# Non-local attention with a cosine transform: the query image split before its patches are taken, paired columns, and one fp32 values matmul a block

**Trace summary.** One profiled execution on the slowest core, in us unless ns is written; L12 is line 12 of the kernel. 1 busy time (PEld: TensorE's weight loads), 2 busy tenths in 40 slices (PEclk: granted clock), 3 DMA queues, 4 the chain that ended last, 5 costly groups with the idle time before them and its releaser, 6 DMA issues.

```text
span 248.6 us, 3974 instructions
## 1 busy us (share of the span) xinstructions
PE 191.4 (77%) x1328; PEld 173.5 (70%) x1328; DVE 159.4 (64%) x327; ACT 129.9 (52%) x255; POOL 119.1 (48%) x110
## 2 busy tenths in 40 slices
PE   0198447653987498699998899999977899992484
PEld 0155446442776397599998899999867699991382
DVE  5956666328576857577765676676968763768602
ACT  5464334874577474776777767657354333230110
POOL 3546060039475766329994745599255970000000
PEclk9997559977799979999999999999999999999555
DMA  5671344370333420202231000003111100002602
GB/s 146 149 126 37 54 74 73 69 198 6 95 75 63 80 52 0 44 3 79 66 94 50 0 0 3 0 1 80 19 47 50 47 3 0 3 0 49 95 3 48
DMA packets 13316, 12.91 MB, mean 52 GB/s; under 512 B 8784, under 2 KB 10896, under 8 KB 12976
## 3 DMA queue, kind: packets, MB, share of 16 engines
q1 hardware_dynamic: 12896, 12.14, 23.4%
q10 hardware_dynamic: 400, 0.52, 0.7%
HBM read 3.91 MB, written 1.18 MB: 20 GB/s over the span
## 4 chain that ended last, share of the span: by engine, by line
PE 44%; DVE 25%; issue 10%; ACT 9%; SPq 8%; DMA 2%; DVEq 0%; POOL 0%; ACTq 0%; POOLq 0%
PE zt L788 13%; PE yt L805 9%; PE ps L768 6%; DVE negm L1255 4%; SPq L408 4%; DVE yl L1270 4%; PE pm L826 3%; SPq L414 3%; PE ps L788 3%; DVE bnst L1075 3%; DVE x L1106 3%; DVE v L1286 3%; ACT nt L989 2%; PE pm L816 2%; ACT yh L1005 2%
## 5 line engine op out<-in xcount | busy, mean ns | idle before, releaser
L591 POOL TENSOR_TENSOR nt<-nt 128x599 f32<-128x599 f32 (+1 forms) x54 | 72.7, 1347 | 60.7 <-ACT nt L997 54.2
L788 PE MATMUL zt<-ident,nt 128*125 128x128 f32 (+1 forms) x468 | 60.6, 276 | 0.1
L788 PEld LDWEIGHTS zt<-ident,nt 128*125 128x125 f32 (+1 forms) x468 | 58.1, 179 | 0.8 <-POOL nt L591 0.3
L1270 DVE TENSOR_TENSOR yl<-zt,yh 125x384 fp32r<-125x384 f32 (+1 forms) x52 | 29.0, 557 | 23.8 <-ACT yh L1005 12.2
L989 ACT ACTIVATE nt<-ps,negm 128x576 f32<-128x576 f32 x32 | 23.7, 742 | 36.0 <-DVE negm L1255 36.0
L997 ACT ACTIVATE nt<-nt,rps 128x599 f32<-128x599 f32 x36 | 28.7, 798 | 19.7 <-DVE rps L1262 19.5
L1005 ACT ACTIVATE yh<-zt 125x384 fp32r<-125x384 f32 (+1 forms) x52 | 25.0, 482 | 12.4 <-PE zt L788 12.2
L805 PE MATMUL yt<-yh,kh 125*128 125x384 f32 (+1 forms) x60 | 24.5, 409 | 7.4 <-DVE yl L1270 7.4
L1286 DVE SCALAR_TENSOR_TENSOR v<-yt,v 32x384 f32<-32x384 f32 (+3 forms) x48 | 26.3, 547 | 2.4 <-PE yt L805 0.9
L768 PE MATMUL ps<-wh,mh 128*128 128x288 f32 x64 | 16.8, 345 | 13.5 <-DVE wr L1251 7.0
L1255 DVE TENSOR_REDUCE negm<-ps 128x1 f32<-128x576 f32 x32 | 24.0, 749 | 4.1 <-PE ps L768 4.0
(11 more groups left out here) (159 smaller groups left out, 355.5 us busy)
## 6 DMA issues: line engine op xcount, KB each, us to landing
nt<-nt SPq DMA_DIRECT2D x12, 285.2 KB, 3.0
x3f<-x SPq DMA_DIRECT2D x6, 288.0 KB, 4.5
vim<-mimg SPq DMA_DIRECT2D x24, 72.0 KB, 2.5
v<-mimg SPq DMA_DIRECT2D x33, 24.0 KB, 1.9
v<-x SPq DMA_DIRECT2D x2, 288.0 KB, 6.8
vim<-mimg SPq DMA_DIRECT2D x12, 48.0 KB, 2.2
x_copy<-v SPq DMA_DIRECT2D x2, 288.0 KB, 2.8
xr<-x_copy SPq DMA_DIRECT2D x4, 144.0 KB, 3.1
```

The costliest lines, as they stand in the source:

```text
L591: pool.tensor_tensor(nt[:, dst, (to + 1) * KP + 1:(to + 1) * KP + 1 + n], nt[:, one, (row1 + 1) * KP + 1:(row1 + 1) * KP + 1 + n], nt[:, o ...
L788: last = nc.tensor.matmul(turned(sums_bank(m), n, col, JW), keys_at(tile, r + dr, n, shift), ident[:, :], start=at == 0, stop=at == len(wo ...
L1270: nc.vector.tensor_tensor(yl[0:n, blk, :].rearrange("p (h j) -> p h j", j=W), turned(sums_bank(m), n), F(yh[0:n, blk, :]).rearrange("p (h ...
```

**Timings so far.**

| what | value |
|---|---|
| the profiled execution | 250.64 us, span 248.6 us |
| granted TensorE clock, mean | 0.9 of full speed |
| busy: PE, DVE, ACT, POOL | 191.4, 159.4, 129.9, 119.1 us |
| POOL row sums, L591 | 54 of 1347 ns |
| POOL low parts of the queries, L581 and L585 | 12 of 1103 ns and 12 of 1016 ns |
| DVE low parts of the sums, L1270 | 52 of 557 ns |
| ACT high parts of the sums, L1005 | 52 of 482 ns |
| DVE additions of taps, L1286 | 48 of 547 ns |
| DVE maxima, L1255 | 32 of 749 ns |
| TensorE's busy share, 140 to 170 us and 170 to 200 us | 29.93 and 26.14 of 30 us |

**Reference program.**

```python
xn = _gn(x)                                            # group norm
embed_w  = prelu(conv1x1(xn, Wa, ba), aa)
match_in = prelu(conv1x1(xn, W1, b1), a1)              # 16 channels, 48x48: the queries
raw_w = extract_patches(embed_w, 6, 2)
ref = prelu(conv1x1(mean2x2(xn), W2, b2), a2)          # 24x24: the keys
w = extract_patches(ref, 3, 1); wn = w / max(norm(w), EPS)
xp = extract_patches(match_in, 3, 1)                   # 144 values for each of 2304 queries
yi = softmax(10 * einsum('blc,bqc->blq', wn, xp), axis=1)   # over 576 keys
yt = transposed_conv(yi, raw_w)                        # stride 2, 6x6 patches
yd = conv3x3(yt, Wd, stride=2) + bd
x = x + yd / 6
out = x + dct(dct(_gn(x), rows), columns)
```

**Change tried.** The match image is computed as 16 high and 16 low channels side by side, row group by row group, before any patch is copied; the patch copies then go straight into the fp32r operands in three groups of chunks, and the split of each chunk disappears. The stationary operand of a score takes every third query. GpSimd adds two pairs of columns for each chunk, and a transpose block has six transposes. The turned sums are copied once, by ScalarE (two blocks) or VectorE (three), and multiplied with the values in one fp32 matmul a block. Even and odd taps are added on 64 partitions in two instructions a chunk and joined at the end of each image. The embedding is fp32 from the quarters of x instead of split from three copies of it. The turning of the first chunk begins at step 11 instead of 9. The diff, cut to its core:

```diff
+BEGIN = 11
...
+GP = JW + 2
+PLANE = ROWS * GP
...
+GROUPS = [(0, 1), (1, 3), (3, NCH)]
+GROUP_OF = [0, 1, 1, 2, 2, 2]
...
-    ("conv1", 1, 8, 6, 1.5), ("squares", 1, 1, 8, 1), ("xh", 0, 2, 9, 3), ("xl", 0, 2, 11, 3), ("bias_a", 0, 1, 11, 1),
+    ("conv1", 1, 8, 6, 1.5), ("squares", 1, 1, 8, 1), ("match", 1, 8, 9, 1.5), ("bias_a", 0, 1, 11, 1),
...
+        def turned(bank, rows, column):
+
+            wrap, plane = divmod(column, TPC)
+            return strided(bank[0:rows, :], PLANE * plane + 1 + wrap, (GP, ROWS), (1, JW))
+
+        def planes(bank, rows):
+
+            return strided(bank[0:rows, :], 1, (PLANE, TPC), (GP, ROWS), (1, JW))
...
             def match_patches(b):
 
-                sp.wait_ge(s_const, 6)
                 sp.wait_ge(s_mimg[b], 1)
-                for t in range(NCH):
+                pitch = mimg.shape[1]
+                for g, (t0, t1) in enumerate(GROUPS):
                     if b:
-                        sp.wait_ge(s_split, NCH * (b - 1) + t + 1)
-                    im2col(mimg, 1 + CHUNK * t, CHUNK, CHUNK, vim, v2 if b or t else None, slice(CHUNK * t, CHUNK * (t + 1)), s_mim[t])
+                        sp.wait_ge(s_sc, TPC * (NCH * (b - 1) + t1))
+                    cols, size = slice(CHUNK * t0, CHUNK * t1), CHUNK * (t1 - t0)
+                    for low, dst, done in ((0, vh, s_vh[g]), (CR, vl, s_vl[g])):
+                        for k, (dx, n) in enumerate(SHIFTS):
+                            src = F(mimg[32 * k + low:32 * k + low + CR, 1 + CHUNK * t0 + dx:1 + CHUNK * t0 + dx + size])
+                            src = bass.AP(src.tensor, src.offset, [[pitch, CR], [CHUNK, n], [1, size]])
+                            sp.dma_start(F(dst[3 * CR * k:3 * CR * k + n * CR, cols]), src).then_inc(done, 16)
+                    if b or g:
+                        at = 1 + CHUNK * (t0 + 2) + SHIFTS[2][0]
+                        for n, low in enumerate((0, 0, CR)):
+                            sp.dma_start(F(vr[CR * n:CR * (n + 1), cols]),
+                                         F(mimg[64 + low:64 + low + CR, at:at + size])).then_inc(s_vr[g], 16)
...
-            def query_low(b, i):
-
-                g = NCH * b + i
-                k = g % 2
-                pool.wait_ge(s_splith, 2 * g + 1)
-                link(pool.tensor_tensor(by_column_group(ml[:, k, :]), in_column_groups(vim[:, :], i),
-                                        F(by_column_group(mh[:, k, :])), ALU.subtract))
-                pool.wait_ge(s_splith, 2 * g + 2)
-                low = by_column_group(mr[32:48, k, :])
-                pool.tensor_tensor(low, in_column_groups(v2[32:48, :], i), F(low), ALU.subtract).then_inc(s_split, 1)
-                pool.wait_ge(s_split, g + 1)
+            def pair(k, which):
+
+                if k >= 2:
+                    pool.wait_ge(s_zt, KB * (k - 1))
+                place, dr = place_of(k)
+                at = (dr + 1) * KP + 1
+                dst = nt[:, COLS + 2 * (k % 2) + which, :]
+                if which == 0:
+                    ins = pool.tensor_tensor(dst[:, at - 1:at + KP * HL], nt[:, place, at - 1:at + KP * HL],
+                                             nt[:, place + 1, at:at + KP * HL + 1], ALU.add)
+                else:
+                    ins = pool.tensor_tensor(dst[:, at:at + KP * HL], nt[:, place + 2, at:at + KP * HL],
+                                             nt[:, place + 1, at - 1:at + KP * HL - 1], ALU.add)
+                ins.then_inc(s_pair, 1)
+                pool.wait_ge(s_pair, 2 * k + which + 1)
...
-                pe.wait_ge(s_xl[b], i + 1)
+                pe.wait_ge(s_x4[b], 16 * 4)
                 o = misc("emb", b, i)
-                v = x3[:, HALFQ * i:HALFQ * (i + 1)].rearrange("p (i u j v) -> p i u j v", u=2, j=WL, v=2)
-                for n in range(4):
-                    at = C * (3 - n)
-                    last = nc.tensor.matmul(o[:, 0:HALF], wsta[:, at:at + 128], v[:, :, n // 2, :, n % 2],
-                                            start=n == 0, stop=n == 3)
+                v = x4[b][:, :].rearrange("p (i u j v) -> p i u j v", u=2, j=WL, v=2)
+                for r in range(2):
+                    for n in range(4):
+                        at = C * (3 - n)
+                        last = nc.tensor.matmul(o[:, REFQ * r:REFQ * (r + 1)], wa4[:, 2 * i + r, at:at + 128],
+                                                v[:, :, n // 2, :, n % 2], start=n == 0, stop=n == 3)
...
-                pairs = ((mh, wh), (mh, wl), (ml, wh), (mr, wr))
-                for n, (m, w) in enumerate(pairs):
-                    for i in range(2):
-                        last = nc.tensor.matmul(scores_of(t)[:, i, 0:HALF], m[:, k, cols], w[b][:, HALF * i:HALF * (i + 1)],
+                gr = GROUP_OF[i]
+                passes = ((vh, wh, s_vh[gr]), (vh, wl, s_vh[gr]), (vl, wh, s_vl[gr]), (vr, wr, s_vr[gr]))
+                for n, (m, w, landed) in enumerate(passes):
+                    if jb == 0 and i == GROUPS[gr][0]:
+                        pe.wait_ge(landed, 48 * (b + 1))
+                    for h in range(2):
+                        last = nc.tensor.matmul(scores_of(t)[:, h, 0:HALF], queries(m, i, jb), w[b][:, HALF * h:HALF * (h + 1)],
...
-                    pe.wait_ge(s_add, NSUMS * b + SUMS_FOR[i])
+                    pe.wait_ge(s_pair, 2 * (k + 1))
                 if m >= FLUSH + 3:
-                    pe.wait_ge(s_yl, m - 3)
+                    wait_copied(pe, m - 4)
                 elif m >= 2:
-                    pe.wait_ge(s_yl, m - 1)
+                    wait_copied(pe, m - 2)
...
-                work = [(place + jb, JW * jb + dj, -dj) for jb in range(TPC) for dj in (0, -1, 1)]
-                for at, (tile, col, shift) in enumerate(work):
-                    last = nc.tensor.matmul(turned(sums_bank(m), n, col, JW), keys_at(tile, r + dr, n, shift),
+                place, dr = place_of(k)
+                first, second = COLS + 2 * (k % 2), COLS + 2 * (k % 2) + 1
+                work = ((first, 0, 0), (first, 1, -1), (second, 2, 0), (place + 2, 1, 1), (place + 2, 3, -1), (place, -1, 1))
+                for at, (tile, column, shift) in enumerate(work):
...
-                for at, (e, y) in enumerate(((kh, yh), (kh, yl), (kl, yh))):
-                    last = nc.tensor.matmul(yt[:, k % 2, 0:CHUNK], e[b][0:n, blk, :], y[0:n, blk, :],
-                                            start=blk == 0 and at == 0, stop=blk == KB - 1 and at == 2)
-                last.then_inc(s_mb, 1)
+                        pe.wait_ge(s_fin, 2 * (k - 1))
+                nc.tensor.matmul(yt[:, k % 2, 0:CHUNK], kf[b][0:n, blk, :], yf[0:n, blk, :], start=blk == 0,
+                                 stop=blk == KB - 1).then_inc(s_mb, 1)
...
+                k, j = divmod(s - BEGIN, TPC)
...
+            def match_high(b, i):
+
+                wait_emptied(act, "conv1", b, i)
+                if i >= 2:
+                    act.wait_ge(s_msp[b], i - 1)
+                elif b:
+                    act.wait_ge(s_msp[b - 1], ROWS - 1 + i)
+                nc.scalar.activation(mhi[:, i % 2, :], mst[:, i % 2, :], ACT.Copy).then_inc(s_mhi[b], 1)
...
-            def sums_high(k, blk):
+            def sums_copied(k, blk):
 
                 n, m = KEYS[blk], KB * k + blk
                 act.wait_ge(s_zt, m + 1)
                 if k:
                     act.wait_ge(s_mb, m - KB + 1)
-                nc.scalar.activation(yh[0:n, blk, :].rearrange("p (h j) -> p h j", j=W), turned(sums_bank(m), n),
-                                     ACT.Copy).then_inc(s_yh, 1)
+                nc.scalar.activation(strided(yf[0:n, blk, :], 0, (1, TPC), (W, ROWS), (TPC, JW)), planes(sums_bank(m), n),
+                                     ACT.Copy).then_inc(s_ya, 1)
...
-            def x3_low(b, i):
-
-                dve.wait_ge(s_xh[b], i + 1)
-                part, cols = slice(C, 2 * C), slice(HALFQ * i, HALFQ * (i + 1))
-                nc.vector.tensor_tensor(x3[part, cols], x3f[part, cols], F(x3[part, cols]),
-                                        ALU.subtract).then_inc(s_xl[b], 1)
...
+                high = F(mhi[:, i % 2, :]).rearrange("p (h w) -> p h w", w=W)
+                rows = mst[:, i % 2, :].rearrange("p (h w) -> p h w", w=W)
+                nc.vector.scalar_tensor_tensor(out=strided(mimg[:, :], at, (CHUNK, NCH), (1, W)), in0=high,
+                                               scalar=lows[0:96, 0:1], in1=rows, op0=ALU.mult,
+                                               op1=ALU.add).then_inc(s_msp[b], 1)
...
+            def sums_copied(k, blk):
 
                 n, m = KEYS[blk], KB * k + blk
-                dve.wait_ge(s_yh, m + 1)
+                dve.wait_ge(s_zt, m + 1)
                 if k:
                     dve.wait_ge(s_mb, m - KB + 1)
-                nc.vector.tensor_tensor(yl[0:n, blk, :].rearrange("p (h j) -> p h j", j=W), turned(sums_bank(m), n),
```

(187 more changed lines are left out.)

185 lines of the change are left out of this document (77 added, 108 removed), and 4 rows, old and new, of tables (BEFORE, BEHIND_PE).

**Effect.** New time over old: 1.0054, so slower.

The changed kernel took 251.9 us (median of 43 runs, 250.22 to 254.5), the one before 251.03 us beside it (42 runs). The ratio is 1.0054, 95% interval 1.0034 to 1.0074: half a per cent slower, where 228 us was forecast. Some executions of any kernel here are slower at a lower clock; ratios leave these out, and times are medians of all runs.

The account below looks back on a forecast made before the run. Engines taking turns until about 100 us, then TensorE to 222 us, were held to bound the kernel. 250 - 12.6 + 3 (fp32 embedding) - 5 + 2 - 9 - 2 gave about 226, plus 2 for pair-sum stalls: 228 us, range 217 to 241.

Parts of the forecast that it names:

- GpSimd's pair sums: Two sums of 1.35 us replacing two splits of 1.0 us, 8.8 us a chunk, under TensorE; 2 us added for stalls.
- the way to the other side: Late pair sums and every-third-column stationary operands lose 1.5 us a chunk, about 256 us; slower by over 2% had chance 0.06.
- The two extra steps of lag: Later turning of the first chunk, in the first stretch, claimed to cost nothing net.
- The exchange in a block: TensorE's transposes fall 0.99 to 0.66 us, values rise 0.53 to 0.65 us; net 0.21 us a block, 12.6 us over twelve chunks.
- the further 5 us: Less work on VectorE and ScalarE was to shrink steady stalls by perhaps 5 us.
- The first stretch: Until about 100 us, engines taking turns: first scores about 2 us later; removed wait, x copies and splits return about 9 us.
- Taking statistics before the last additions: Statistics taken before the last additions were to save 2 us.

**Why the prediction was wrong.**

The prediction was that 250 us would become 228 us; 251.9 us was measured. **The main cause is that two costs, which the sum put at nothing, took back all that the change saves: the scores' stationary operand at every third query and the turning that begins two steps later.** With neighbouring queries instead the changed kernel took 6.5 us less, with the turning two steps earlier 5.0 us less, and with both 242.6 us, 9.3 us less and 3.5% under the kernel before. With neighbouring queries the column sums add columns that do not belong together, so these runs price that cost and are no repair.

The two costs are 9.3 us of a miss of 23.9 us. Where the rest went was not isolated. The trace of the kernel without both costs says when: it was ahead of the kernel before by 3.9 us at step 18 of 36, counted from 0 (117.1 against 121.0 us), by 7.4 us at step 30 (159.3 against 166.7 us) and by 7.2 us at the end (spans of 241.4 and 248.6 us), so what comes after step 30 brought nothing more. Between 110 and 190 us TensorE waited there 5.7 us for GpSimd's pair sums, for which the sum had allowed 2 us.

- **The strided operand was left out of the sum.** It was named only as part of the way to the other side, at a chance of 6%. In the kernel before, the splits on ScalarE and GpSimd also laid each step's 128 queries side by side (`by_column_group` in the diff); that went with them. In the changed kernel's trace the load of a stationary operand takes 265 ns instead of 188 ns, and a score step 1.43 us instead of 1.05 us. With neighbouring queries instead, the changed kernel took 245.4 us; the kernel before with every third query took 256.9 us instead of 251.0 us. The pace says it most plainly: between steps 18 and 30 a chunk took 11.4 us before, 11.5 us after, and 10.4 us after with neighbouring queries. What the exchange of the block's work and the lighter engines saved, 1.0 us a chunk, the scores spent. The Trainium skill, "Advanced Engine Details and Errata", section "Memory Cachelines", says that SBUF is read in lines of 16 bytes and that at least two hits on a line are needed for full speed. By that rule queries 12 bytes apart, 1.3 to a line, load slowly, and the trace agrees with its 265 ns.

- **The two extra steps of lag, put at nothing net, were not free.** The transposes began at 92.7 us instead of 79.2 us, past idle time of TensorE: between 80 and 110 us it was busy for 23.6 us of 30 us. With the first chunk turned from step 9 again it was busy for 27.6 us there, and the kernel took 246.95 us. Work held back in a stretch with idle time has to be done in one without, at the end.

- **The exchange in a block was sized right, but it was not TensorE's alone to give.** Six transposes in 0.66 us and one fp32 values matmul in 0.65 us are the predicted figures. But the sum took the whole difference, 12.6 us, off the time, because it held TensorE to be the limit from 100 to 222 us. That engine was busy for 29.93 of 30 us from 140 to 170 us, yet from 165.45 to 194.23 us the kernel before's own chain of waits leaves it and runs through ScalarE and VectorE:

```profile
165.45 0.48 ACT yh L1005
...
169.83 0.56 DVE yl L1270
...
193.62 0.57 DVE yl L1270
...
194.23 0.79 PE yt L805 x3
```

  In the kernel before, the exchange alone gave about 2 us (ratio 0.9922). That VectorE's and ScalarE's splitting of the sums holds the chunk there is what that trace suggests; it was not isolated by a run. In the changed kernel, which has one copy instead of the split, the saving does come through, 1.0 us a chunk between steps 18 and 30, as the run with neighbouring queries shows. The gain belongs to the exchange and the lighter copying together, so the further 5 us that the sum took for fewer stalls could not be added to it. The Trainium skill, "Perfetto Trace Analysis", section "Identifying the Most-Contended Engine", says that the busy share of matmuls is not a good measure of how close a kernel is to roofline, and names the busy share of the stationary loads as one to use. Here both were full, 29.93 and 29.08 of 30 us from 140 to 170 us in the kernel before, and neither told how little shorter matmuls would bring.

- **The first stretch was to give 7 us net and lost 3.6 us by the tenth step (79.8 us against 76.3 us).** By step 18 the scores were level again (120.3 against 121.0 us), but with 11 blocks of transposes begun instead of 14. With the turning from step 9 again it came at 121.4 us with 14 blocks begun, level with before; only with neighbouring queries as well was it 3.9 us ahead. Three parts of the early loss show in the traces. The match image, with eight more instructions on ScalarE and eight on VectorE, was ready at 30.5 us instead of 27.4 us. The 24 copies in larger groups kept SyncE's queue for 22.7 us, where 33 had kept it for 20.3 us: they carried 2664 KB instead of 1512 KB, since low parts are copied too. VectorE's wait for them thus moved from 47.4 us to 52.5 us and stayed, 2.9 us long instead of 4.15 us. And the fp32 embedding, 2.2 to 3.1 us a half instead of 1.2 us, stands on TensorE ahead of two of these steps. The copies that the split added on ScalarE are not the reason: without them for the second image the kernel took 251.2 us and the stretch from step 4 to 9 was as long (28.3 against 28.6 us). How the rest divides was not isolated.

- **The end did not become shorter.** Taking statistics before the last additions was to save 2 us. From the end of the last transposes to the last instruction it is about 23.6 us in both traces. The joins of even and odd taps, 1.73 and 0.95 us, are new on VectorE there and use up what four earlier statistics and two fewer additions save; the sum had no term for them.

**What to carry to other kernels.**

When a layout is changed so that one pass falls away, price what every other reader of that tile then reads: here the pairs of columns that spared a third of the transposes made each stationary operand of the scores a read of every third element. If the pass also put data in order, that order goes with it. And a busy engine is shown to be the limit by shortening its work alone, not by its busy share; a saving that comes through only when a neighbouring engine is relieved too must be counted once. When a dependent stage is delayed to let its inputs form, check whether it leaves a stretch in which its engine is idle.

**What the runs showed of the hardware.**

- Loading a 128x128 fp32r stationary operand took 188 ns with neighbouring elements and 265 ns with every third one, in two kernels, however the operand had been written; the matmuls of 288 columns behind it went from 295 to 341 ns in the records, and a pass of two from 0.27 to 0.36 us. Both came back when the step alone was taken out, so at least a part of the longer load was not hidden.
- The time that an issue held SyncE's queue was not set by its size alone: three issues of 192 KB in all held it for 1.87 us, three of 576 KB for 2.73 us, and three more of 576 KB right behind them for 4.94 us.
